# Gathers written out, and gathered rows added to edge rows from PSUM

**Profiler page.** The page is one execution under the profiler, slowest core; times in us unless marked ns, Lnnn a source line. Parts: engine busy times, 40 slices in busy tenths (PEclk is TensorE's granted clock), DMA queues, the critical chain, the costliest instruction groups (busy, mean ns, idle before and its releaser), DMA issues.

```text
span 901.0 us, 12144 instructions
## 1 busy us (share of the span) xinstructions
PE 757.6 (84%) x3154; PEld 547.1 (61%) x3155; DVE 470.1 (52%) x753; ACT 278.6 (31%) x290; POOL 305.7 (34%) x264
## 2 busy tenths in 40 slices
PE   1466657767797779999599999999999999999992
PEld 0223323333343348878378788888888888888882
DVE  7445455555565654475772646353454635345420
ACT  2413222132222235244133334253233524323310
POOL 1677777777677600000022122211212221131110
PEclk9778978898898999997599999999999999999997
DMA  8777888788888701116254737343463624445004
GB/s 306 274 254 274 310 302 281 249 308 297 275 284 274 280 1 47 42 52 224 74 195 132 228 116 223 90 155 114 140 210 117 209 77 156 140 128 174 12 12 137
DMA packets 48538, 161.59 MB, mean 179 GB/s; under 512 B 5950, under 2 KB 5966, under 8 KB 43480
## 3 DMA queue, kind: packets, MB, share of 16 engines
q1 hardware_dynamic: 26048, 98.52, 29.8%
q0 software_dynamic: 18288, 54.87, 21.3%
q10 hardware_dynamic: 4184, 7.99, 2.5%
HBM read 146.99 MB, written 16.92 MB: 182 GB/s over the span
## 4 chain that ended last, share of the span: by engine, by line
PE 47%; POOL 20%; issue 17%; DMA 8%; DVE 4%; DVEq 1%; POOLq 1%; ACT 1%
POOL xg L354 17%; PE ps L1041 13%; PE ps L1045 13%; PE ps L1043 13%; DMA rows<-x_rows,slot_i 4%; PE ps L1035 4%; POOL idx L349 3%; DMA sum_rows<-y_sb,target 2%; PE ps L1089 1%; PE ps L1184 1%; PE ps L1154 1%; DVE stats L613 1%; DMA xg<-xn_rows,idx 1%; DMA xn_rows<-xn 1%; DMA x_sb<-in_x_dram 1%
## 5 line engine op out<-in xcount | busy, mean ns | idle before, releaser
L1089 PE MATMUL ps<-ea,onehot 128*128 128x512 f32 (+1 forms) x386 | 206.3, 688 | 87.9 <-DVE onehot L702 87.7
L354 POOL DMA_INDIRECT xg<-xn_rows,idx x157 | 191.9, 1222 | 69.8 <-issue 38.4
L1089 PEld LDWEIGHTS ps<-ea,onehot 128*128 128x128 f32 (+1 forms) x386 | 81.4, 220 | 181.8 <-issue 170.3
L389 POOL DMA_INDIRECT sum_rows<-y_sb,target x24 | 52.4, 2184 | 318.2 <-DVE y_sb L940 318.2
L678 DVE TENSOR_TENSOR ea<-ea,xg 128x2048 f32<-128x2048 f32 (+1 forms) x40 | 90.0, 2251 | 106.2 <-DMA xg<-xn_rows,idx 106.2
L445 ACT ACTIVATE ea<-ea 128x2048 f32<-128x2048 f32 (+1 forms) x40 | 75.2, 1879 | 215.6 <-DVE ea L678 215.6
L1041 PE MATMUL ps<-gu_h,rT_h 128*128 128x512 f32 x384 | 106.0, 398 | 1.9 <-DVE rT_l L920 1.5
L1043 PE MATMUL ps<-gu_l,rT_h 128*128 128x512 f32 x384 | 103.3, 391 | 0.0
L1045 PE MATMUL ps<-gu_h,rT_l 128*128 128x512 f32 x384 | 102.8, 389 | 0.0
L927 DVE TENSOR_TENSOR hid<-hid,ps 128x512 f32<-128x512 f32 x48 | 30.8, 682 | 121.7 <-ACT hid L532 121.7
L379 POOL DMA_INDIRECT rows<-x_rows,slot_i x28 | 32.2, 1149 | 168.3 <-DVE slot_i L898 133.7
(11 more groups left out here) (194 smaller groups left out, 867.4 us busy)
## 6 DMA issues: line engine op xcount, KB each, us to landing
ea<-in_edge_attr_dram SPq DMA_DIRECT2D x39, 1024.0 KB, 6.7
raw<-in_L_ffn_w_gate_dram SPq DMA_DIRECT2D x32, 512.0 KB, 3.9
raw<-in_L_ffn_w_up_dram SPq DMA_DIRECT2D x32, 512.0 KB, 4.8
raw<-in_L_ffn_w_down_dram SPq DMA_DIRECT2D x32, 512.0 KB, 4.7
x_rows<-xn ACTq DMA_DIRECT2D x2, 1280.0 KB, 7.1
sum_rows<-x_sb ACTq DMA_DIRECT2D x2, 1280.0 KB, 6.6
xg<-xn_rows,idx POOLq DMA_INDIRECT x157, 5.4
out_dram<-sum_rows SPq DMA_DIRECT2D x1, 2496.0 KB, 9.2
```

Source lines behind the costliest of these rows:

```text
L354: pool.indirect_dma_start(xg[0:parts, r, j, :], None, xn_dram[:, :], bass.IndirectOffsetOnAxis(ap=idx[0:parts, r, j:j + 1], axis=0)).then_ ...
L389: pool.indirect_dma_start(sum_dram[:, :], bass.IndirectOffsetOnAxis(ap=target[:, n:n + 1], axis=0), y_sb[:, :], None, compute_op=ALU.add). ...
L1089: pe.matmul(acc, onehot[0:parts, j, :], ea[0:parts, r, j, :], start=(j == 0), stop=(j == width - 1)).then_inc(s_seg, J // width)
```

**Timings so far.**

| what | us |
|---|---|
| three runs: median (lowest to highest) | 902.43 (896.22 to 903.16) |
| profiled execution: span | 901.0 |
| TensorE, products busy | 757.6 (84%) |
| VectorE busy | 470.1 (52%) |
| GpSimd busy | 305.7 (34%) |
| ScalarE busy | 278.6 (31%) |

**Task.**

```python
# xn = layernorm(x); x (1250, 512), edge_attr (20000, 512), all float32
msg = relu(xn[src] + edge_attr)
agg = segment_sum(msg, dst, num_segments=1250)
h = xn + agg
h = xn + (relu(h @ W1 + b1) @ W2 + b2)
x = x + batchnorm(h) * gamma + beta
x = x + moe(layernorm(x))           # 8 experts, 2 for each row, width 1024
```

**Modification.** GpSimd's gathers are written out in plain order, without a loop, and take their indices straight from `srcT`; the copy to `idx` is gone. ScalarE copies the gathered rows to PSUM banks 4 to 7 in two halves (1,024 elements a partition each), and VectorE adds each half to `ea` from there. A gather waits for ScalarE's copies of the step five before. On ScalarE the copies of step g + 1 stand ahead of the relu of step g.

```diff
-                pool.tensor_copy(idx[:, r, :], srcT[:, bass.ds(g, 1), :].rearrange("p a j -> p (a j)")
-                                 ).then_inc(s_idxc, 1)
-                pool.wait_ge(s_idxc, count)
-                pool.sem_inc(s_idxr, 1)
+            def gathers(g, parts=P, width=J):
                 for j in range(width):
-                    pool.indirect_dma_start(xg[0:parts, r, j, :], None, xn_dram[:, :],
-                                            bass.IndirectOffsetOnAxis(ap=idx[0:parts, r, j:j + 1], axis=0)
-                                            ).then_inc(s_xg[r], 16)
+                    pool.indirect_dma_start(xg[0:parts, g % RING, j, :], None, xn_dram[:, :],
+                                            bass.IndirectOffsetOnAxis(ap=srcT[0:parts, g, j:j + 1], axis=0)
+                                            ).then_inc(s_xg[g % RING], 16)
...
-            with pool.Fori(1, ROUNDS - 1) as i:
-                for r in range(RING):
-                    g = i * RING + r
-                    pool.wait_ge(s_sum, g - RING + 1)
-                    gathers(g, g + 1, r)
...
+            for g in range(NSTEP):
+                if g >= RING:
+                    pool.wait_ge(s_xgp, (g - RING + 1) * HALVES)
                 if g < NFULL:
-                    gathers(g, g + 1, r)
+                    gathers(g)
...
+            def to_psum(r, g, count, width=J):
+                act.wait_ge(s_xg[r], count * 16 * J - 16 * (J - width))
+                for h in range(HALVES if width == J else 1):
+                    n = min(HJ, width)
+                    if not isinstance(g, int) or g:
+                        act.wait_ge(s_sum, g * HALVES - (HALVES - 1) + h)
+                    act.copy(ps[:, 4 + h * HJ:4 + h * HJ + n, :], xg[:, r, h * HJ:h * HJ + n, :]
+                             ).then_inc(s_xgp, HALVES if width < J else 1)
+
             def relu(r, count, width=J):
-                act.wait_ge(s_sum, count)
+                act.wait_ge(s_sum, count * HALVES)
                 act.activation(ea[:, r, 0:width, :], ea[:, r, 0:width, :], ACT.Relu).then_inc(s_msg, 1)
 
+            act.wait_ge(s_turned, 1)
+            to_psum(0, 0, 1)
             with act.Fori(0, ROUNDS - 1) as i:
                 for r in range(RING):
+                    to_psum((r + 1) % RING, i * RING + (r + 1), i + 1 + (r + 1) // RING)
                     relu(r, i * RING + (r + 1))
...
-            def add(r, count, width=J):
+            def add(r, g, count, width=J):
 
                 dve.wait_ge(s_ea[r], count * 16)
-                dve.wait_ge(s_xg[r], count * 16 * J - 16 * (J - width))
-                dve.tensor_tensor(ea[:, r, 0:width, :], ea[:, r, 0:width, :], xg[:, r, 0:width, :], ALU.add
-                                  ).then_inc(s_sum, 1)
+                for h in range(HALVES if width == J else 1):
+                    n = min(HJ, width)
+                    dve.wait_ge(s_xgp, g * HALVES + (h + 1))
+                    dve.tensor_tensor(ea[:, r, h * HJ:h * HJ + n, :], ea[:, r, h * HJ:h * HJ + n, :],
+                                      ps[:, 4 + h * HJ:4 + h * HJ + n, :], ALU.add).then_inc(s_sum, HALVES if width < J else 1)
```

More of the change, by code:

```diff
@@ L40, in gnn_moe_program @@
     RING = 5
+    HALVES = 2
+    HJ = J // HALVES
     ROUNDS = NSTEP // RING
@@ L139, in gnn_moe_program @@
         srcT = sb("srcT", [P, NSTEP, J], I32)
-        idx = sb("idx", [P, RING, J], I32)
         span = sb("span", [NSTEP, 2])
@@ L202, in gnn_moe_program @@
         s_xg = [sem(f"s_xg{r}") for r in range(RING)]
-        s_idxc, s_idxr, s_sum, s_msg, s_step = sems("s_idxc s_idxr s_sum s_msg s_step")
+        s_turned, s_xgp, s_sum, s_msg, s_step = sems("s_turned s_xgp s_sum s_msg s_step")
         s_hot, s_seg, s_acc, s_agg = sems("s_hot s_seg s_acc s_agg")
@@ L344, in _ @@
             pool.iota(em8_i[:, :], pattern=[[1, NX]], base=-NX, channel_multiplier=0).then_inc(s_const, 1)
-            def gathers(g, count, r, parts=P, width=J):
-                pool.tensor_copy(idx[:, r, :], srcT[:, bass.ds(g, 1), :].rearrange("p a j -> p (a j)")
-                                 ).then_inc(s_idxc, 1)
-                pool.wait_ge(s_idxc, count)
-                pool.sem_inc(s_idxr, 1)
+            def gathers(g, parts=P, width=J):
                 for j in range(width):
-                    pool.indirect_dma_start(xg[0:parts, r, j, :], None, xn_dram[:, :],
-                                            bass.IndirectOffsetOnAxis(ap=idx[0:parts, r, j:j + 1], axis=0)
-                                            ).then_inc(s_xg[r], 16)
+                    pool.indirect_dma_start(xg[0:parts, g % RING, j, :], None, xn_dram[:, :],
+                                            bass.IndirectOffsetOnAxis(ap=srcT[0:parts, g, j:j + 1], axis=0)
+                                            ).then_inc(s_xg[g % RING], 16)
             pool.wait_ge(s_idx, 1)
             pool.wait_ge(s_xnd, 16 * len(GROUPS))
-            for r in range(RING):
-                gathers(r, r + 1, r)
-            with pool.Fori(1, ROUNDS - 1) as i:
-                for r in range(RING):
-                    g = i * RING + r
-                    pool.wait_ge(s_sum, g - RING + 1)
-                    gathers(g, g + 1, r)
-            for r in range(RING):
-                g = NSTEP - RING + r
-                pool.wait_ge(s_sum, g - RING + 1)
+            for g in range(NSTEP):
+                if g >= RING:
+                    pool.wait_ge(s_xgp, (g - RING + 1) * HALVES)
                 if g < NFULL:
-                    gathers(g, g + 1, r)
+                    gathers(g)
                 else:
-                    gathers(g, g + 1, r, TAILP, 1)
+                    gathers(g, TAILP, 1)
             pool.wait_ge(s_sloti, 1)
@@ L451, in _ @@
                 g = NSTEP - RING + r
+                if g + 1 < NSTEP:
+                    to_psum((r + 1) % RING, g + 1, ROUNDS, J if g + 1 < NFULL else 1)
                 relu(r, g + 1, J if g < NFULL else 1)
@@ L672, in _ @@
             settled()
-            def add(r, count, width=J):
+            dve.sem_inc(s_turned, 1)
+            def add(r, g, count, width=J):
                 dve.wait_ge(s_ea[r], count * 16)
-                dve.wait_ge(s_xg[r], count * 16 * J - 16 * (J - width))
-                dve.tensor_tensor(ea[:, r, 0:width, :], ea[:, r, 0:width, :], xg[:, r, 0:width, :], ALU.add
-                                  ).then_inc(s_sum, 1)
+                for h in range(HALVES if width == J else 1):
[3 more added lines that the diff above has]
+                                      ps[:, 4 + h * HJ:4 + h * HJ + n, :], ALU.add).then_inc(s_sum, HALVES if width < J else 1)
             unit = dve.alloc_register("unit")
@@ L709, in _ @@
             dve.wait_ge(s_agg0, len(GROUPS))
-            add(0, 1)
-            add(1, 1)
+            add(0, 0, 1)
+            add(1, 1, 1)
             dve.wait_ge(s_spanv, 1)
@@ L715, in _ @@
                     segment(i * RING + r)
-                    add((r + 2) % RING, i + 1 + (r + 2) // RING)
+                    add((r + 2) % RING, i * RING + (r + 2), i + 1 + (r + 2) // RING)
             def split_low(i):
@@ L729, in _ @@
                 if r + 2 < RING:
-                    add(r + 2, ROUNDS, J if g + 2 < NFULL else 1)
+                    add(r + 2, g + 2, ROUNDS, J if g + 2 < NFULL else 1)
             accumulate(dve.snap(unit, min_val=1, max_val=NSTEP * NT + 1))
```

**Predicted.** The bound was to move from GpSimd to the DMA engines: instead of saving 2.24 us a step, 0.85 us for some 40 steps, 34 to 36 us in all, giving 866 us, 845 to 888 us in 8 of 10 cases.

**Outcome.** New time over old: 0.9114, so faster.

The kernel takes 820.77 us after (median of 4 runs, 816.02 to 825.24) against 899.33 us before (median of 4 runs, 893.73 to 903.16); the ratio is 0.9114, 95% interval 0.9041 to 0.9187. The profiled execution spans 814.2 us. On the page after, GpSimd is busy 240.0 us, ScalarE 351.8, VectorE 473.3 and TensorE's products 726.0.

A forecast was written before the change was run, and what follows sets the result against it.

The forecast's parts named there:

- Holding up the gathers: Edge stage: 2.29 us VectorE add of two SBUF operands delays GpSimd's gathers; PSUM operand saves 4 x 0.26 us a step.
- The index copy and its gap: Edge stage, GpSimd: written-out gathers save 0.71 us of copy and 0.5 us of gap behind it a step.
- the DMA floor: Edge stage: DMA at full share, about 347 GB/s, allows 6.0 us a step; taken 6.4 us at share 0.95.
- ScalarE and VectorE: Edge stage: two ScalarE copies about 1 us each, 3.9 us a step with relu; VectorE half adds about 1.2 us each.
- The slower way: Edge stage: relu behind the next step's ScalarE copy could set the step at 7.7 us, about 920 us; slower chance 0.04.

**Why the direction was right and the size wrong.**

**The cause.** The kernel is faster, 820.8 us instead of 899.3, because GpSimd bounded the edge stage and the change takes away both things that delayed its gathers: VectorE's 2.29 us add of two SBUF operands, which held up whichever gather met it, and the index copy in a loop. With the gathers alone written out the kernel took 870.7 us, with the PSUM operand alone 846.7 us. The step between gathers of 512 edges fell from 7.31 us to 6.36 and 5.84, and with both to 5.06.

**Holding up the gathers: right, and shown.** In the kernel before, from 70 to 300 us, 22 gathers began while an add of 2,048 ran; 21 of them were held and ended 0.82 to 0.84 us after the add, however early they had begun (the other began within 0.03 us of the add's start). An undisturbed gather takes 0.95 us in all, and of the 22 gathers that began less than 0.95 us ahead of an add none took over 0.97 us. With the change 56 gathers began while a half add from PSUM ran, from 70 to 220 us, and none took over 0.96 us. How long an add holds the gathers follows its length and where its operands lie, as these runs with the gathers written out show (mean gather from 70 to 220 us; time lost is four times its excess over 0.953 us, the median; the step comes from the first and last gather):

| the add | mean gather us | lost a step us | step us | time us |
|---|---|---|---|---|
| SBUF, one of 2,048 | 1.282 | 1.32 | 6.36 | 870.7 |
| SBUF, two of 1,024 | 1.114 | 0.64 | 5.70 | 840.7 |
| SBUF, two of 1,024, from ScalarE's copy | 1.111 | 0.63 | 5.62 | 844.1 |
| SBUF, four of 512 | 1.001 | 0.19 | 5.23 | 820.8 |
| PSUM, two of 1,024 (the change) | 0.958 | 0.02 | 5.06 | 820.8 |

The step grows by what the gathers lose: 1.30 us against 1.32 in the first row, 0.64 against 0.64 in the second. The Trainium skill bears on this: "SBUF — State Buffer", section "Who interferes with whom", says that a VectorE instruction with two SBUF inputs contends with a GpSimd instruction that reads SBUF, and that one with at most one SBUF input, outside the two-port modes, does not; by its section "Summary: rules for kernel authors" the second to issue blocks fully until the first finishes. The traces agree where the add comes first: the gathers, which take their indices from SBUF, are held to the end of the add (1.90 to 3.06 us each before the change), and not with the PSUM operand (0.958 us in the mean). In the other order the runs differ from it and show no block: before the change adds began while a gather was under way, 0.04 to 0.90 us after its start, and all adds of 2,048 from 70 to 300 us took 2.28 to 2.35 us.

**The index copy and its gap: right in the sum with the stall, not in the split.** The prediction took 1.2 us a step for the copy and its gap and 1.04 us for the add's stall. A part of the first was itself stall from the add: the copy's mean was 0.713 us before and 0.204 us with the PSUM operand. Alone, writing the gathers out gained 0.95 us a step, and with the add out of the way 5.84 - 5.06 = 0.78 us; the stall was worth 6.36 - 5.06 = 1.30 us, or 7.31 - 5.84 = 1.47 us. The sum held because both parts were read off one step and what was to be left of it, four gathers at 1.25 us, was right.

**The step that failed: the DMA floor.** The prediction read 5.0 us a step off GpSimd's rows, a saving of 2.24 us, and then took most of it back, because the DMA engines were to become the bound: it scaled 288 GB/s at a busy share of 0.83 to 347 GB/s at full share, and so put a step at 6.0 to 6.4 us and the time at 866 us, 845 at the least. The saving in fact came in full, 2.25 us a step, at 403 GB/s. GpSimd still sets the step: four gathers of 0.958 us with 0.30 us behind each make 5.03 us of the 5.06, and of its 36.3 us of idle time from 70 to 220 us 35.0 are those gaps and only 1.2 a wait for ScalarE's copies. The gathers do land later, 8.2 us after their issue in the median instead of 5.4, but with five buffers in the ring GpSimd hardly waits for that.

A busy share of the DMA engines is no linear measure of what is left: from 100 to 200 us it was 0.82 at 284 GB/s before, 0.89 at 321 with the gathers written out, 0.96 at 360 with PSUM alone, and 1.02 at 403 after. The share rose by a quarter while the rate rose by two fifths. The trace before held the counter-evidence: from 182.3 to 184.3 us it moved 422 GB/s, and from 110 to 120 us 376 GB/s at a share of 0.95, above the supposed ceiling. Where the DMA engines would bound the step these runs don't show, only that it is at 5.06 us or below. Why a byte takes more of the share when the engines are less loaded, no run here isolates.

Beside this, the Trainium skill's "DMA: Bandwidth & Descriptors", section "Where 436 GB/s comes from", puts the limit of transfers between HBM and SBUF near 358 GB/s, a core's half of the 716 GB/s of its HBM stack, and that of the fabric at about 435; the 403 GB/s held over 100 us by this kernel, which runs on one core, lie above the first and below the second, and the measurement decides. By 358 GB/s, as an estimate from that page, a step of 2.1 MB would have taken 5.9 us, and it took 5.06.

**ScalarE and VectorE: right.** Copies of 1.009 us and half adds of 1.215 us were forecast as about 1 and 1.2 us. ScalarE stands at 74 us of the 100 from 100 to 200 us and VectorE at 84, so both still fit.

**The slower way: it did not come.** ScalarE's relu of a step now stands behind its copy of the next step's rows; the prediction feared that this could make a step 7.7 us. It cost nothing that can be seen at 5.06 us. What the change does cost is at the end of the stage: TensorE is now nearly always busy (91 us of the 100 from 100 to 200 us), falls behind the gathers and needs 31.6 us after the last one instead of 20.5. So 88 us saved in the gathers became 78 us at the end of the stage, and the other 9 us between the two profiled executions lie behind it, in code that the change doesn't touch, most of them in one stretch where TensorE's granted clock was 1.00 (2.4 GHz) instead of 0.80 (a part of it at 1.2 GHz).

**What PSUM was worth.** It is one way to end the stall and not the only one: with the gathers written out, an add from SBUF cut in four took 820.8 us, the same as the change (at a step of 5.23 us instead of 5.06), with ScalarE at 34 us of the 100 from 100 to 200 us instead of 74.

**What to carry to other kernels.**

Where GpSimd issues gathers on the critical path, look for single gathers several times longer than the median and see which VectorE operation they end behind; then give that operation an operand in PSUM, or cut it into short pieces, which here took the same time and needed no other engine. Don't scale a DMA busy share to a ceiling on the rate: look first for the fastest stretches in the same trace, which here were above the scaled figure.

**What the runs showed that was not expected.**

- A held gather needs 0.82 to 0.84 us after the add that held it, of the 0.95 us that it takes by itself, and gathers begun as little as 0.04 us before an add were not held, while the adds still took 2.28 to 2.35 us. By this, a gather seems to be open to the hold only near its start.
- A gather can slip through between two adds that follow each other on VectorE without a gap: with the half adds from 156.31 to 158.66 us it was through at 158.35, and with four adds from 150.59 to 153.13 us at 152.10. Not always at the first chance: one gather of 2.72 us outlasted a half add of 1.22 us and two of the one-hot operations behind it, and ended 0.83 us after the third.
- The DMA engines moved 403 GB/s over 100 us of mixed edge loads and gathered rows of 2 KB, and their recorded busy share passed 1 (1.02).
